# Gated delta recurrence with eight rotary modes: tables weighed at another place, and token rows in the other half of the partitions

## The diff under test

`weigh` moves in ACT's order from places 10 to 15 to places 14 and 15 of the scan, and its wait for the loaded tables is split in two, one for each half of the tables. In the step in which the last sequence of a head is rotated, DVE does the second half of the keys ahead of the first half of the queries. The token rows of the two modes of a pair swap halves: the matmuls from features to token rows (scores, keys by token, the read of the state) write the other half of the partitions than they read, and so does the one back to features (the write of the state); the loads of gates and the columns of factors go to the other half as well. The solves stay in their half.

```diff
--- before.py
+++ after.py
@@ -532,7 +532,7 @@
         def move(copy, done, arr, c2):
             for e in range(2):
                 for p in range(PAIRS):
-                    src = raw[64 * c2:64 * c2 + 64, arr, :, 2 * p + e::M].rearrange(
+                    src = raw[64 * c2:64 * c2 + 64, arr, :, 2 * p + 1 - e::M].rearrange(
                         "t (b i) h -> t h b i", i=NT)
                     dst = cols[64 * e:64 * e + 64, :, arr, p, c2::2].rearrange(
                         "t (h b) i -> t h b i", b=B)
@@ -688,9 +688,9 @@
         PE_PLACES = [[], ["merge"], ["score 6"], ["score 7"], ["keys 0"], ["next 0"], ["keys 1"], [],
                      ["turn 0"], ["keys 2"], ["turn 1"], ["keys 3"], ["next 1"], ["turn 2"], ["next 2"], ["turn 3"]]
         ACT_PLACES = [["merge"], ["exp 6"], ["exp 7"], [], ["keys 0"], ["keys 1"], ["keys 2"], ["keys 3"],
-                      ["turn 0"], ["keys 4", "next 0"], ["weigh 0", "keys 5", "turn 1"], ["weigh 1", "keys 6", "next 1"],
-                      ["weigh 2", "keys 7", "next 2"], ["weigh 3", "turn 2", "next 3"], ["weigh 4", "weigh 5"],
-                      ["weigh 6", "weigh 7", "turn 3"]]
+                      ["turn 0"], ["keys 4", "next 0"], ["keys 5", "turn 1"], ["keys 6", "next 1"],
+                      ["keys 7", "next 2"], ["turn 2", "next 3"], ["weigh 0", "weigh 1", "weigh 2", "weigh 3"],
+                      ["turn 3", "weigh 4", "weigh 5", "weigh 6", "weigh 7"]]
 
         with nc.Block() as block:
             @block.sync
@@ -716,7 +716,7 @@
                             if e:
                                 sp.wait_ge(landed[u], 32 * n + 16)
                             sp.dma_start(DB[at:at + C, :, cs, :].rearrange("p a c i -> p a (c i)"),
-                                         G_s[n // B, n % B, u, e::2, ts].unsqueeze(0).broadcast_to([C, PAIRS, T // 2])).then_inc(landed[u], 16)
+                                         G_s[n // B, n % B, u, 1 - e::2, ts].unsqueeze(0).broadcast_to([C, PAIRS, T // 2])).then_inc(landed[u], 16)
 
                 def load_tab(h):
                     for k in range(2):
@@ -837,10 +837,11 @@
                 def weigh(h, i):
 
                     z, p = i // PAIRS, i % PAIRS
-                    if i == 0:
-                        both_reach(act, l_tab, 64 * (h + 1))
-                        if h:
-                            act.wait_ge(rot_q, 2 * B * h)
+                    if p == 0:
+
+                        both_reach(act, l_tab, 64 * h + (32 * (z + 1) if h else 64))
+                    if i == 0 and h:
+                        act.wait_ge(rot_q, 2 * B * h)
                     act.activation(tab[:, 2 + z, p], tab[:, z, p], ACT.Copy, scale=weight[:, h, p:p + 1]).then_inc(weighed, 1)
 
                 def prepare_part(k, what):
@@ -956,6 +957,8 @@
                 for k in STEPS:
                     a, b = k + 1, k + 2
                     prepares, rotates = real(a), real(b)
+
+                    last = b % B == B - 1
                     if prepares:
                         take(a, 0)
                         take(a, 1)
@@ -980,16 +983,16 @@
                     if rotates:
                         if b % B == 0:
                             dve.wait_ge(weighed, 8 * (b // B + 1))
-                        products(b, True, 0)
+                        products(b, not last, int(last))
                     if prepares:
                         take(a, 5)
                     if rotates:
-                        total(b, True, 0)
-                        products(b, False, 1)
+                        total(b, not last, int(last))
+                        products(b, last, int(not last))
                     if prepares:
                         take(a, 6)
                     if rotates:
-                        total(b, False, 1)
+                        total(b, last, int(not last))
                     if prepares:
                         decayed(a, 2)
                         decayed(a, 3)
@@ -1074,12 +1077,12 @@
                     out = bank(n, c)[:, :].rearrange("p (a g i) -> p a g i", a=PAIRS, i=C)
                     for p in range(PAIRS):
                         for e in range(2):
-                            f = slice(64 * e, 64 * e + 64)
-                            pe.matmul(out[64 * e:64 * e + C, p].rearrange("p (z u) i -> p z (u i)", z=2), KP[f, key, p, t0:t1],
+                            f, to = slice(64 * e, 64 * e + 64), 64 * (1 - e)
+                            pe.matmul(out[to:to + C, p].rearrange("p (z u) i -> p z (u i)", z=2), KP[f, key, p, t0:t1],
                                       KP[f, kq, p, t0:t0 + SPAN], start=True, stop=True)
                         for e in range(2):
-                            f = slice(64 * e, 64 * e + 64)
-                            last = pe.matmul(out[64 * e + C:64 * e + SPAN, p, 0::3, :], KP[f, key, p, t1:t1 + C],
+                            f, to = slice(64 * e, 64 * e + 64), 64 * (1 - e)
+                            last = pe.matmul(out[to + C:to + SPAN, p, 0::3, :], KP[f, key, p, t1:t1 + C],
                                              KP[f, kq, p, t1:t1 + C], start=True, stop=True)
                     last.then_inc(pe_s, 1)
 
@@ -1093,16 +1096,16 @@
                         t0 = SPAN * (2 * c2 + z)
                         for p in range(PAIRS):
                             for e in range(2):
-                                f = slice(64 * e, 64 * e + 64)
-                                last = pe.matmul(token_rows[f, z, p, :], KP[f, n % 3, p, t0:t0 + SPAN], ident[f, f], start=True, stop=True)
+                                f, to = slice(64 * e, 64 * e + 64), slice(64 * (1 - e), 64 * (1 - e) + 64)
+                                last = pe.matmul(token_rows[to, z, p, :], KP[f, n % 3, p, t0:t0 + SPAN], ident[f, f], start=True, stop=True)
                     last.then_inc(pe_kd, 1)
 
                 def read_state(k, c):
                     pe.wait_ge(act_f, WRITES * k + c)
                     for p in range(PAIRS):
                         for e in range(2):
-                            f = slice(64 * e, 64 * e + 64)
-                            last = pe.matmul(KS[f, 0, p, :], KP[f, k % 3, p, SPAN * c:SPAN * c + SPAN], S[f, c % 2, p, :], start=True, stop=True)
+                            f, to = slice(64 * e, 64 * e + 64), slice(64 * (1 - e), 64 * (1 - e) + 64)
+                            last = pe.matmul(KS[to, 0, p, :], KP[f, k % 3, p, SPAN * c:SPAN * c + SPAN], S[f, c % 2, p, :], start=True, stop=True)
                     last.then_inc(pe_r, 1)
 
                 def solve_values(k, c):
@@ -1135,8 +1138,8 @@
                         pe.wait_ge(kd_done, SUPER * (k + 1))
                     for p in range(PAIRS):
                         for e in range(2):
-                            f = slice(64 * e, 64 * e + 64)
-                            last = pe.matmul(KS[f, 1, p, :], KD[f, k % 2, p, c, :], W[f, p, :], start=(c == 0 and p == 0), stop=(p == PAIRS - 1))
+                            f, at = slice(64 * e, 64 * e + 64), slice(64 * (1 - e), 64 * (1 - e) + 64)
+                            last = pe.matmul(KS[f, 1, p, :], KD[at, k % 2, p, c, :], W[at, p, :], start=(c == 0 and p == 0), stop=(p == PAIRS - 1))
                     last.then_inc(pe_f, 1)
 
                 def place_of(c):
```

## What the kernel has to compute

```python
def step(S, inp):                     # scanned over T = 512 tokens, M = 8 modes, B = 8, H = 8
    q_t, k_t, v_t, b_g, b_beta = inp
    S = S * jnp.exp(b_g)[..., None, None]
    kv = jnp.einsum('mbhk,mbhkv->mbhv', k_t, S)
    dv = (v_t[None] - kv) * b_beta[..., None]
    S = S + k_t[..., :, None] * dv[..., None, :]
    o_t = jnp.einsum('mbhk,mbhkv->mbhv', q_t, S)
    return (S, o_t)
_, ys = jax.lax.scan(step, S0, (qt, kt, vt, gt, bt))   # qt, kt: rotated and normalised, per head and mode
mode_w = jax.nn.softmax(mode_logits, axis=-1)
o = jnp.einsum('tmbhv,hm->bthv', ys, mode_w)
```

## The kernel as it stood

| what | us |
|---|---|
| median of the timed runs (lowest, highest) | 4337.47 (4314.27, 4340.89) |
| the profiled execution's own time | 4315.98 |
| span of its profile | 4314.2 |
| TensorE busy (matmuls) | 3700.1 (86%) |
| VectorE busy | 3549.2 (82%) |
| ScalarE busy | 2900.0 (67%) |
| mean granted TensorE clock, as a share of full speed | 0.942 |

### Profiler output for the unedited kernel

The page is one execution under the profiler, slowest core; times in us unless marked ns, Lnnn a source line. Parts: engine busy times, 40 slices in busy tenths (PEclk is TensorE's granted clock), DMA queues, the critical chain, the costliest instruction groups (busy, mean ns, idle before and its releaser), DMA issues. The chain is left out here.

```text
span 4314.2 us, 194233 instructions
## 1 busy us (share of the span) xinstructions
PE 3700.1 (86%) x85713; PEld 3023.6 (70%) x85713; DVE 3549.2 (82%) x6909; ACT 2900.0 (67%) x9768; POOL 379.0 (9%) x220
## 2 busy tenths in 40 slices
PE   4513898899899989998999799979997999969999
PEld 2202787778778867886788688868876888756666
DVE  5766899799979988998899889979997899825665
ACT  5753677777677767776777677767776777744443
POOL 1230000000100100100010000000000000000000
PEclk8755899999999999998999999999999999989999
DMA  4664122221221222222222222222212221121110
GB/s 110 164 174 121 57 63 67 62 63 58 77 58 58 58 77 58 58 64 71 58 60 65 68 59 67 61 66 64 63 58 69 60 63 58 45 72 28 35 35 8
DMA packets 345515, 289.30 MB, mean 67 GB/s; under 512 B 147032, under 2 KB 292320, under 8 KB 342624
## 3 DMA queue, kind: packets, MB, share of 16 engines
q1 hardware_dynamic: 344672, 276.86, 23.2%
HBM read 215.92 MB, written 60.82 MB: 64 GB/s over the span
## 5 line engine op out<-in xcount | busy, mean ns | idle before, releaser
L941 DVE TENSOR_TENSOR run_EL<-run_XL 128x30 f32<-128x30 f32 (+14 forms) x1920 | 644.6, 336 | 66.0
L942 DVE TENSOR_TENSOR run_XL<-run_XL,run_EL 128x30 f32<-128x30 f32 (+14 forms) x1920 | 637.3, 332 | 65.9
L1011 POOL TENSOR_TENSOR run_DB<-run_DB,run_below 128x1024 f32<-128x1024 f32 x128 | 305.6, 2387 | 3145.4 <-DVE run_KP L928 1683.4
L1078 PE MATMUL run_SP<-run_KP 64*32 64x128 f32 x8192 | 556.9, 275 | 27.0 <-DVE run_SC L904 12.8
L814 ACT ACTIVATE run_DB<-run_DB,run_col 128x64 f32<-128x64 f32 x2048 | 541.4, 350 | 4.8 <-POOL run_DB L1011 1.0
L904 DVE TENSOR_TENSOR run_SC<-run_SP,run_DB 128x512 f32<-128x512 f32 x512 | 341.2, 684 | 193.0 <-PE run_SP L1082 118.7
L821 ACT ACTIVATE run_KD<-run_PR,run_col 128x64 f32<-128x64 f32 x2048 | 481.8, 329 | 17.1 <-PE run_PR L1097 9.1
L1078 PEld LDWEIGHTS run_SP<-run_KP 64*32 64x32 f32 x8192 | 414.6, 108 | 95.8 <-issue 74.8
L827 ACT ACTIVATE run_R<-run_KS,run_col 128x64 f32<-128x64 f32 x1792 | 416.9, 326 | 62.4 <-PE run_KS L1105 62.0
L1097 PE MATMUL run_PR<-ident,run_KP 64*64 64x64 f32 x8192 | 301.9, 224 | 153.1 <-ACT run_KD L821 153.1
L834 ACT ACTIVATE run_Sdec<-run_S,run_decay 128x64 f32<-128x64 f32 x1536 | 416.9, 374 | 0.0
(11 more groups left out here) (200 smaller groups left out, 7348.5 us busy)
## 6 DMA issues: line engine op xcount, KB each, us to landing
run_DB<-G_s SPq DMA_DIRECT2D x512, 128.0 KB, 2.9
run_EG<-EG_s SPq DMA_DIRECT2D x512, 128.0 KB, 2.9
KQ_s<-proj_win SPq DMA_DIRECT2D x32, 768.0 KB, 7.4
run_win<-KQ_s SPq DMA_DIRECT2D x256, 96.0 KB, 1.9
run_tab<-TAB_s SPq DMA_DIRECT2D x64, 256.0 KB, 3.6
run_V<-V_s SPq DMA_DIRECT2D x128, 128.0 KB, 3.1
V_s<-proj_vv SPq DMA_DIRECT2D x64, 128.0 KB, 3.1
TAB_s<-tab_tab SPq DMA_DIRECT2D x64, 128.0 KB, 2.4
```

The lines of the kernel that those rows point to most:

```text
L941: v.link(dve.tensor_tensor(e, bcast(XL[:, r + 1:, r], 2, done), bcast(XL[:, r, 0:done], 1, rows), ALU.mult))
L942: less = dve.tensor_tensor(XL[:, r + 1:, 0:done], XL[:, r + 1:, 0:done], e, ALU.subtract)
L1078: pe.matmul(out[64 * e:64 * e + C, p].rearrange("p (z u) i -> p z (u i)", z=2), KP[f, key, p, t0:t1], KP[f, kq, p, t0:t0 + SPAN], start=Tr ...
```

## Forecast, written ahead of the run

It took TensorE and VectorE as both nearly full in ordinary steps, with ACT's wait for tables lengthening 7 steps. Gain 146 - 35 = 111 us, seams 5 us: 4337 - 111 + 5 = 4231 us, range 4190 to 4285.

## Timing with the edit

Run time went down by 2.5%.

The changed kernel takes 4222.86 us (median of four times; 4213.00 to 4237.09) against 4333.26 us for the kernel before (4314.27 to 4340.89; the 4337.47 given ahead is the higher of the two middle ones of the same four times): a ratio of 0.9754, with a 95% interval of 0.971 to 0.9798. The span of its profile is 4211.2 us, 103.0 us shorter than before.

What follows compares the result with a forecast made beforehand.

Steps and rivals of the forecast that it cites:

- The forecast of when the tables would be wanted: Weighing at the scan's end: tables wanted near 1185.9 us, last load lands just before 1187.67; 0 to 1 us wait may stay.
- The forecast that about 5 us per head would come back: Eight weighings together before the next sequence's merges delay the next step by about 5 us; 5 us x 7 = 35 us.
- the whole excess of the stalled step: Step in which a new head's tables are weighed: 71.9 us against 51.0 us ordinarily, 20.9 us more, laid to ACT's wait.
- 146 read from one head: Longer steps at new heads, from one head's 20.9 us: about 7 x 20.9 = 146 us.
- The forecast for the seams of the swap: Straight after crossed group: each seam may cost one 27 ns interval, two per 64 x 8 sequences; 28 us at most, 5 counted.
- The strongest way to the other side: Each step's 26 crossed groups take some 0.2 us more, 333 us over 64 steps, time 4559 us; slower by over 1%: 0.07.

## Looking back

### Why the prediction was right, and where one of its steps was not

**The main cause is a wait in ACT's fixed order.** ACT weighed a new head's tables (multiplied them by the mode weights) in the middle of a scan, before the tables had landed from HBM, and the copies of the scan stood behind that one instruction. At the head whose rows are shown, ACT stood 16.44 us, and TensorE was dry for 17.63 us: its next group in order writes a buffer that ACT first had to read out, with an instruction behind the weighing. The rows of the two engines in the kernel before that show it:

```profile
1188.30 0.91 ACT L821 ACTIVATE run_KD<-run_PR,run_col 128x64 f32<-128x64 f32 x4
1189.35 0.90 PE L1097 MATMUL run_PR<-ident,run_KP 64*64 64x64 f32 x12 [17.63 <-ACT run_KD L821]
```

This happened at 7 heads, 114.2 us of ACT's waiting in all. Moved to the last two places of the scan, the weighing meets tables that have landed or are about to, and 5.2 us of waiting are left. The seven steps in which tables are weighed went from 72.55 to 55.75 us on average and gave 117.6 us; the median fell from 4333.26 to 4222.86 us. That ACT can't pass over a waiting instruction is also what the Trainium skill says, in PSUM — Partial Sum Buffer's section Engine vs sequencer instructions ("ScalarE/VectorE/GpSimdE queues are strict FIFO"); the trace agrees: with 16.44 us of idle time ahead of the weighing, the copies that needed no table came after it.

Three runs show that the wait is the cause, and neither the place of the weighing nor the swap of the halves; the kernel before, timed beside them, took 4319.63 us. With the weighing moved, its wait split and VectorE's order changed, but no swap, the kernel took 4207.15 us, 0.9748 of before. With the weighing left at its old places, and only the table loads issued earlier, so that they landed before ACT wanted them, it took 4204.29 us, 0.974 of before. With the swap alone it took 4331.04 us, 1.0022 of before. In a fourth run, the changed kernel with all eight weighings at place 12 behind one wait, 9.6 us of waiting per head were left and it took 4300.25 us, 0.9963 of before. Here 4280 us had been expected, and time did not follow the wait us for us. The seven steps with weighings have a mean of 66.63 us, 10.9 us more than in the changed kernel, for 8.9 us more of waiting. And of the 56 others five took 54 to 57 us at a mean granted clock of 0.88 to 0.94, which makes the rest; what lowered the clock there stays open.

**The forecast of when the tables would be wanted held.** It put the end of an undisturbed step 51.0 us after the one before, near the landing of the last table, and counted 0 to 1 us of wait. Measured: 5.2 us over 7 heads, 0.7 us each; the loads started at the same point of the step (36.6 us into it; before, 36.4), and ACT came to the weighing 49.4 us into it.

**The forecast that about 5 us per head would come back held in size, but its reason was told askew.** It took the whole excess of the stalled step, 20.9 us, for the wait, and then added a delay by weighings that stand together. The step lengths speak for another reading: the eight weighings, 5.1 us of ACT's time, were part of the 20.9 us of before as well (16.4 + 5.1 = 21.5), and they stayed. The excess of these steps is still 5.2 us on average, and 4.2 us where the weighings are spread over the scan and wait for nothing, so that standing together costs little. Over the seven steps the excess was 7 x 22.1 = 155 us before, against 146 read from one head, and 7 x 5.2 = 36 us after, against 35. No run without the weighings shows it directly.

**The forecast for the seams of the swap was wrong.** A group of matmul passes is called straight here where it writes the half of the partitions that it reads, and crossed where it writes the other half. The forecast said that where a straight group follows a crossed one, two passes in turn would write the same columns of the array and one interval would be lost, up to 28 us in all, of which 5 were counted. The trace shows an overlap in its place. TensorE's rows at such a seam, the write of the state and then the value solve, in the kernel before (both straight):

```profile
1129.12 0.68 PE L1139 MATMUL run_KS<-run_W,run_KD 64*64 64x64 f32 x16
1129.63 0.63 PE L1116 MATMUL run_WP<-run_V,run_XN 64*64 64x64 f32 x16
```

and after (the write crossed):

```profile
1118.05 0.51 PE L1142 MATMUL run_KS<-run_W,run_KD 64*64 64x64 f32 x10
1118.34 0.27 PE L1119 MATMUL run_WP<-run_V,run_XN 64*64 64x64 f32 x2
1118.39 0.28 PE L1142 MATMUL run_KS<-run_W,run_KD 64*64 64x64 f32 x3
...
1118.51 0.51 PE L1119 MATMUL run_WP<-run_V,run_XN 64*64 64x64 f32 x11
```

The first passes of the solve now start while the last of the write are still to start, and the 32 passes take 1118.51 + 0.51 - 1118.05 = 0.97 us instead of 1129.63 + 0.63 - 1129.12 = 1.14 us. In six ordinary steps, the seams of this kind that stand unmixed in the timelines take 1.09 to 1.15 us before (38 seams) and 0.93 to 0.98 us after (23), and TensorE is busy 280.31 us instead of 289.15. The time gains nothing by it: with the swap alone an ordinary step stays at 50.6 us (before 50.4), and the kernel at 1.0022 of before, with an interval of 1.0005 to 1.004. That is some 11 us more, not far from the 5 us that were counted, but not for the reason that was given: here the size came out by luck, and where the 11 us lie stays open. VectorE is busy 284 to 285 of 303 to 306 us in these steps, in each of these kernels; that it sets their length is argued from this share and was not tried by making it shorter. The miss was worth little, since the relief of TensorE shortened no step: the forecast 4231 us stood 8 us from the measured 4222.86.

**The strongest way to the other side**, that crossed groups take half as long again, did not come: a read of the state, of sixteen passes, takes 0.68 us crossed as it did straight. First the row of before, then of after:

```profile
1130.27 0.68 PE L1105 MATMUL run_KS<-run_S,run_KP 64*64 64x64 f32 x16
1119.20 0.68 PE L1108 MATMUL run_KS<-run_S,run_KP 64*64 64x64 f32 x16 [0.18 <-ACT run_S L888]
```

**What stays open.** VectorE's changed order in a head's last step was not tried apart from the weighing; the table loads did not start earlier in the step by it, and the kernel before with only the table loads issued earlier reached 0.974 of before without it. How much of a stalled step goes to the lower clock was not measured apart. In the kernel before, the granted clock was 0.50 of full speed, 1.2 of 2.4 GHz, in the 5 us from 1189 to 1194 us, where TensorE came back from its dry stretch (stretch, its length, then busy us and instructions of PE, PEld, DVE, ACT and POOL, granted clock, DMA share, GB/s):

```profile
1184.00:1189.00 5.00, 0.00 (x0) 0.00 (x0) 2.48 (x3) 1.33 (x5) 0.48 (x1) 0.50 0.41 105
1189.00:1194.00 5.00, 4.65 (x84) 4.56 (x86) 0.00 (x0) 2.44 (x9) 0.00 (x0) 0.50 0.01 3
```

In the changed kernel it was 1.00 through the whole of the same step.

### What to carry to other kernels

Where an engine has one fixed order, look at what each instruction for later work waits for, and when that will have landed: one that stands for a load in the middle of a serial scan stops the engines that wait for the copies behind it (here TensorE, for 17.63 us), and it can be mended as well by issuing the load earlier (0.974 of before) as by asking later (0.9748). The price is the whole time to the next instruction that the scan needs, so that other late work queued in front of it counts too: a wait of 9.14 us plus 5.00 us of weighings left TensorE dry for 13.78 us. Look also at whether a second engine is as full before you relieve a full one: here 1.5 us off TensorE's 48 us in a step of 50.5 shortened no step, with VectorE busy 47.5 us of it.

### What the runs showed of the hardware that was not expected

In these traces a straight group of 64 x 64 passes overlaps with a crossed one ahead of it at their seam, although the program gives them in a fixed order: sixteen passes of each took 0.97 us together, against 1.14 us where both were straight. The Trainium skill says, in TensorEngine Tiling (Array Packing), section Key Properties, that "Tiles operate independently"; the trace agrees at this seam by these 0.17 us.
